# Two score streams of an attention kernel 15 slots apart in place of 18, with the turned maxima transferred straight into the operand rows

### What is the reference?

```python
def attention(x):                                  # B=8, T=512, E=128, H=16, KVH=8, HD=4
    q = rope((x @ Wq).reshape(B, T, 2 * H, HD)).reshape(B, T, H, 2, HD)
    k = rope((x @ Wk).reshape(B, T, 2 * KVH, HD)).reshape(B, T, KVH, 2, HD)
    v = (x @ Wv).reshape(B, T, KVH, 2 * HD)
    q1, q2 = q[:, :, :, 0], q[:, :, :, 1]
    k1, k2 = repeat(k[:, :, :, 0], 2), repeat(k[:, :, :, 1], 2)
    attn = causal_attn(q1, k1, repeat(v, 2)) - lambda_full * causal_attn(q2, k2, repeat(v, 2))
    return (rms_norm(attn) * rms_w * (1 - LAMBDA_INIT)).reshape(B, T, E) @ Wo
x = layernorm(x + attention(x))
route = softmax(x @ router_w + router_b)           # 8 experts
y = silu(a) * g @ w2[e]                            # a, g = split(x @ w1[e]), e = argmax(route)
out = layernorm(x + y * max(route))
```

### What was edited?

The loop of 306 slots becomes one of 303: beside (g, t) each slot carries (late_g, late_t), which lie 3 slots further on, and everything that belongs to ScalarE's scores and to what follows from them goes by the late pair. So ScalarE's scores of a superstep come 15 slots behind VectorE's, and a slot now pairs units of unlike `CH`, so of unlike part widths. The turn of the maxima stands ahead of the scores of slot 2 in place of behind them. Its result goes from `mturn` straight into the rows of `qd` in four DMAs, in place of two DMAs to DRAM and two back; for that the operand rows are laid out with j outside v. In the per-batch chain the places of `wo`, `norm`, `turn_x1`, `router`, `chances`, `rank` and of the jobs `stats`, `choose`, `chance` and `place` move up by some slots for batches 0 to 5.

```diff
+EARLY = NC * LAG - 15
+SLOTS = [divmod(n, NC) + divmod(n + EARLY, NC) for n in range(NC * PHASES - EARLY)]
...
-PAIR_USES = [(2, "turn_max", 1), (4, "turn_ot", 3)]
+MAX_SLOT, OT_SLOT = 2, 4
...
-CHAIN = {"turn_attn": (8, 8), "wo": (9, 8), "norm": (10, 3), "turn_x1": (10, 8), "router": (11, 2),
-         "chances": (11, 6), "rank": (12, 2), "sort": (12, 6)}
+CHAIN = {"turn_attn": (8, 8), "wo": (9, 4), "norm": (9, 8), "turn_x1": (10, 3), "router": (10, 8),
+         "chances": (11, 3), "rank": (11, 7), "sort": (12, 6)}
...
-JOBS = {"weigh": (6, 10, 3), "guess": (7, 4, 5), "stats": (9, 17, 6), "choose": (11, 9, 8), "chance": (12, 0, 2),
-        "place": (12, 8, 3)}
+JOBS = {"weigh": (6, 10, 3), "guess": (7, 4, 5), "stats": (9, 10, 6), "choose": (11, 2, 8), "chance": (11, 10, 2),
+        "place": (12, 2, 3)}
...
+def first_uses(g, t):
+    return [("turn_max", g - 1)] if t == MAX_SLOT and 0 <= g - 1 < NS else []
...
-            def max_out(s):
+            def max_rows(s):
                 wait(sp, s_sfree, ST_OUT[ST_NO["turn_max", s]])
-                for j in range(2):
-                    sp.dma_start(max_rows[s, :, :, :, j].rearrange("r k v q l -> (r k v) q l"),
-                                 mturn[:, L * j:L * j + L]).then_inc(s_mw, 16)
-
-            def max_in(s):
-                wait(sp, s_mw, 32 * (s + 1))
                 for r in range(2):
                     lo = group_of(s, r) + KROWS
-                    sp.dma_start(qd[lo:lo + MAXROWS, s % 2].rearrange("p v j t -> p (v j t)"),
-                                 max_rows[s, r].rearrange("k v j q l -> k (v j q l)")).then_inc(s_mrow[s % SUPER], 16)
+                    for j in range(2):
+                        sp.dma_start(qd[lo:lo + MAXROWS, s % 2, j].rearrange("p v t -> p (v t)"),
+                                     mturn[48 * r:48 * r + 48, L * j:L * j + L]).then_inc(s_mrow[s % SUPER], 16)
...
+            for g, t, late_g, late_t in SLOTS:
+                s = late_g - LAG
+                for name, n in first_uses(g, t):
+                    use(name, n)
+                for h in range(2):
+                    scores(g, t, s, late_t, h)
+                for name, n in uses(g, t, late_g, late_t):
+                    use(name, n)
+                if 0 <= s < NS:
+                    for step in PV_AT.get(late_t, []):
+                        pv(s, step)
+                if 0 <= s - 1 < NS:
+                    for step in PV_TAIL_AT.get(late_t, []):
+                        pv(s - 1, step)
...
                 if name == "turn_max":
-                    wait(act, s_mw, 32 * n)
+                    if n:
+                        wait(act, s_mrow[(n - 1) % SUPER], MAXED * ((n - 1) // SUPER + 1))
```

More of the change, by code:

```diff
@@ L158, in chain_at, with uses @@
     return None
-def uses(g, t):
+def first_uses(g, t):
+    return [("turn_max", g - 1)] if t == MAX_SLOT and 0 <= g - 1 < NS else []
+def uses(g, t, late_g, late_t):
     found = []
-    for slot, name, lag in PAIR_USES:
-        if slot == t and 0 <= g - lag < NS and (name, g - lag) not in TAIL_NO:
-            found.append((name, g - lag))
+    if late_t == OT_SLOT and 0 <= late_g - LAG - 1 < NS - 1:
+        found.append(("turn_ot", late_g - LAG - 1))
     for slot, name, lag in BATCH_USES:
@@ L171, in uses @@
     for name in CHAIN_USES:
-        b = chain_at(name, g, t)
+        b = chain_at(name, late_g, late_t)
         if b is not None:
@@ L181, in rings @@
     nat_at, st_at = [], []
[L182 to L202, removed]
+    for g, t, late_g, late_t in SLOTS:
+        if g < NS:
+            for u in (2 * t, 2 * t + 1):
+                nat["max", g, u] = len(nat_at)
+                nat_out += 1
+                nat_at.append(nat_out)
+        for name, n in first_uses(g, t):
+            st[name, n] = len(st_at)
+            st_out += 1
+            st_at.append(st_out)
+        if 0 <= late_g - LAG < NS:
+            for u in (2 * late_t, 2 * late_t + 1):
+                st["exp", late_g - LAG, u] = len(st_at)
+                st_out += 1
+                st_at.append(st_out)
+        for name, n in uses(g, t, late_g, late_t):
+            if name in FOR_DVE:
+                nat[name, n] = len(nat_at)
+                nat_out += 1
+                nat_at.append(nat_out)
+            else:
+                st[name, n] = len(st_at)
+                st_out += 4 if name == "v" else 1
+                st_at.append(st_out)
     return nat, st, nat_at, st_at
@@ L223, in build @@
         qk_parts = nc.dram_tensor("qk_parts", (B, 2, 2, SUPER * 2, TERMS, HD // 2, 4, T), BF16).ap()
-        max_rows = nc.dram_tensor("max_rows", (NS, 2, 3, 2, 2, NB, L), BF16).ap()
         x_sorted = nc.dram_tensor("x_sorted", (SORTED_ROWS, XW), F32).ap()
@@ L392, in build @@
         s_msp = sem("s_msp")
-        s_mw = sem("s_mw")
         s_mrow = [sem(f"s_mrow{i}") for i in range(SUPER)]
@@ L518, in build @@
         LOADED = 16 * 2
-        MAXED = 16 * 2
+        MAXED = 16 * 4
         @block.sync
         def _(sp):
-            def max_out(s):
+            def max_rows(s):
                 wait(sp, s_sfree, ST_OUT[ST_NO["turn_max", s]])
-                for j in range(2):
-                    sp.dma_start(max_rows[s, :, :, :, j].rearrange("r k v q l -> (r k v) q l"),
-                                 mturn[:, L * j:L * j + L]).then_inc(s_mw, 16)
-            def max_in(s):
-                wait(sp, s_mw, 32 * (s + 1))
                 for r in range(2):
                     lo = group_of(s, r) + KROWS
-                    sp.dma_start(qd[lo:lo + MAXROWS, s % 2].rearrange("p v j t -> p (v j t)"),
-                                 max_rows[s, r].rearrange("k v j q l -> k (v j q l)")).then_inc(s_mrow[s % SUPER], 16)
+                    for j in range(2):
+                        sp.dma_start(qd[lo:lo + MAXROWS, s % 2, j].rearrange("p v t -> p (v t)"),
+                                     mturn[48 * r:48 * r + 48, L * j:L * j + L]).then_inc(s_mrow[s % SUPER], 16)
             sp.dma_start(xt_s[:, :], xT[:, 0]).then_inc(s_xt, 16)
@@ L561, in _ @@
                 if 0 <= g - 1 < NS:
-                    max_out(g - 1)
-                    max_in(g - 1)
+                    max_rows(g - 1)
                 for a in range(2):
@@ L645, in nat_part @@
                 for c in range(2):
-                    m = pe.matmul(bk[L * c:L * c + L, cols], qd[lo:lo + KROWS, s % 2, second, c, L * n:L * n + L],
-                                  kd[lo:lo + KROWS, s % 2, second, c, 0:keys],
+                    m = pe.matmul(bk[L * c:L * c + L, cols], qd[lo:lo + KROWS, s % 2, c, second, L * n:L * n + L],
+                                  kd[lo:lo + KROWS, s % 2, c, second, 0:keys],
                                   start=False, stop=True, skip_group_check=True)
@@ L665, in st_part, with order_of, scores @@
                     m = pe.matmul(bk[L * c:L * c + L, cols],
-                                  kd[lo:lo + KROWS + MAXROWS, s % 2, second, c, L * n:L * n + L],
-                                  qd[lo:lo + KROWS + MAXROWS, s % 2, second, c, queries],
+                                  kd[lo:lo + KROWS + MAXROWS, s % 2, c, second, L * n:L * n + L],
+                                  qd[lo:lo + KROWS + MAXROWS, s % 2, c, second, queries],
                                   start=False, stop=True, skip_group_check=True)
                 return m
[L671 to L675, removed]
+            def order_of(i):
+                return [0] if i == 0 else [1] if i == NB else [0, 1] if 2 * i > NB else [1, 0]
+            def scores(g, t, s, late_t, h):
+                u, v = 2 * t + h, 2 * late_t + h
+                first, then = order_of(CH[t]) if g < NS else [], order_of(CH[late_t]) if 0 <= s < NS else []
+                if first:
                     if u == 0:
@@ L680, in scores @@
                     nat_mask(g, u)
-                if has_st:
-                    s = g - LAG
-                    if u == 0:
+                if then:
+                    if v == 0:
                         wait(pe, s_mrow[s % SUPER], MAXED * (s // SUPER + 1))
[L685 to L691, removed]
+                    st_wait(pe, ST_NO["exp", s, v])
+                    st_mask(s, v)
+                for k in range(2):
+                    if k < len(first):
+                        m = nat_part(g, u, first[k])
+                        if k == len(first) - 1:
                             m.then_inc(s_nat, 1)
-                    if has_st:
-                        m = st_part(g - LAG, u, second)
-                        if second == order[-1]:
+                    if k < len(then):
+                        m = st_part(s, v, then[k])
+                        if k == len(then) - 1:
                             m.then_inc(s_st, 1)
@@ L990, in _ @@
             nc.scalar.activation(lam_d[:, 2:4], lam_d[:, 0:2], ACT.Exp).then_inc(s_lexp, 1)
[L992 to L1003, removed]
+            for g, t, late_g, late_t in SLOTS:
+                s = late_g - LAG
```

(61 more changed lines are left out.)

### What does the profiler show before the change?

How to read it: one execution, slowest core, us unless ns; L and a number is a source line. 1 busy time by engine, 2 the same in 40 slices (tenths; PEclk the granted TensorE clock), 3 DMA queues, 4 the chain that set the end, 5 groups by cost and what they waited for, 6 DMA issues and landing times.

```text
span 641.5 us, 29739 instructions
## 1 busy us (share of the span) xinstructions
PE 573.1 (89%) x12409; PEld 323.8 (50%) x12409; DVE 516.0 (80%) x1285; ACT 425.5 (66%) x896; POOL 311.5 (49%) x509
## 2 busy tenths in 40 slices
PE   3299999999999998999999899999998789699982
PEld 0144444444443454444445444444444678599972
DVE  2287899998997899899989989999965598566662
ACT  1202889888886897887889788888788335244431
POOL 3322132562555385655638565531536135455674
PEclk9755999999997999998999999999999899699997
DMA  3523313311331332133133113312006752655570
GB/s 121 170 60 104 97 33 82 104 50 36 88 105 39 100 95 63 50 89 105 41 94 109 53 50 91 89 45 58 25 12 230 222 151 82 197 193 193 185 249 21
DMA packets 44486, 63.86 MB, mean 100 GB/s; under 512 B 13440, under 2 KB 35584, under 8 KB 44080
## 3 DMA queue, kind: packets, MB, share of 16 engines
q1 hardware_dynamic: 38816, 54.38, 28.7%
q0 software_dynamic: 2272, 4.69, 2.0%
q10 hardware_dynamic: 3264, 2.89, 1.5%
HBM read 43.88 MB, written 21.65 MB: 102 GB/s over the span
## 4 chain that ended last, share of the span: by engine, by line
PE 55%; DVE 28%; issue 6%; DMA 5%; POOL 3%; ACT 2%; SPq 1%; ACTq 0%; POOLq 0%; DVEq 0%
DVE mr L1327 17%; PE bank L712 14%; PE bank L646 9%; PE bank L628 8%; PE bank L838 7%; PE bank L720 3%; PE bank L851 3%; PE bank L723 2%; PE bank L749 2%; PE bank L665 1%; PE bank L759 1%; DVE rl L1313 1%; DMA rope<-in_c_rope 1%; DMA x_sorted<-x_all,pos_u 1%; PE bank L730 1%
## 5 line engine op out<-in xcount | busy, mean ns | idle before, releaser
L1327 DVE TENSOR_REDUCE mr<-bank 128x8 f32<-128x512 f32 x576 | 368.6, 680 | 44.7 <-PE bank L646 41.1
L909 ACT ACTIVATE work<-bank 128x512 f32<-128x512 f32 x576 | 314.0, 602 | 64.0 <-PE bank L665 61.5
L646 PE MATMUL bank<-kd,qd 24*64 24x192 bf16 (+7 forms) x2048 | 172.9, 296 | 0.0
L712 PE MATMUL bank<-work,v_aug 128*32 128x512 f32 (+7 forms) x2048 | 172.7, 421 | 0.0
L628 PEld LDWEIGHTS bank<-bits 32*64 32x64 bf16 x4608 | 78.3, 105 | 182.5 <-DVE mr L1327 130.8
L665 PE MATMUL bank<-qd,kd 27*64 27x128 bf16 (+7 forms) x2048 | 162.6, 287 | 0.0
L628 PE MATMUL bank<-bits 32*64 32x64 bf16 (+2 forms) x4608 | 132.4, 213 | 28.2 <-DVE mr L1327 14.3
L838 PE MATMUL bank<-xr,wbuf 128*128 128x256 f32 (+1 forms) x368 | 76.9, 364 | 4.4 <-DVE xr L1582 3.8
L1086 POOL CAST msplit<-mt 128x32 bf16<-128x32 f32 x32 | 6.8, 211 | 135.7 <-DVE mt L1337 135.6
L838 PEld LDWEIGHTS bank<-xr,wbuf 128*128 128x128 f32 x368 | 63.8, 200 | 12.8 <-DVE xr L1582 4.9
L712 PEld LDWEIGHTS bank<-work,v_aug 128*32 128x32 f32 x2048 | 45.4, 108 | 47.4 <-ACT work L909 17.3
(11 more groups left out here) (182 smaller groups left out, 621.6 us busy)
## 6 DMA issues: line engine op xcount, KB each, us to landing
wbuf<-in_w SPq DMA_DIRECT2D x23, 768.0 KB, 4.5
qk_parts<-parts SPq DMA_DIRECT2D x90, 128.0 KB
kd<-qk_parts SPq DMA_DIRECT2D x64, 96.0 KB
qd<-qk_parts SPq DMA_DIRECT2D x64, 96.0 KB
x_sorted<-in_c_pad SPq DMA_DIRECT2D x9, 390.0 KB, 4.3
xr<-x_sorted SPq DMA_DIRECT2D x16, 130.0 KB, 3.5
xt_s<-in_xT SPq DMA_DIRECT2D x8, 256.0 KB, 3.8
xn<-in_x SPq DMA_DIRECT2D x7, 256.0 KB, 3.8
```

The source lines that it names most:

```text
L646: m = pe.matmul(bk[L * c:L * c + L, cols], qd[lo:lo + KROWS, s % 2, second, c, L * n:L * n + L], kd[lo:lo + KROWS, s % 2, second, c, 0:key ...
L712: m = pe.matmul(pv_b[32 * t:32 * t + 32, L * kb:T], v_aug[:, vb, kv + v, kb, :], cols, start=kb == 0, stop=True, skip_group_check=True)
L909: nc.scalar.activation(prob[:, pos, r, :], st_b[no % ST_RING][:, :], ACT.Exp, scale=HD ** -0.5).then_inc(s_sfree, 1)
L1327: V.tensor_reduce(mr[:, s % 2, u % 2, i, i:i + NB], nat_b[no % NAT_RING][:, :].rearrange("p (n t) -> p n t", t=L), AX.X, ALU.max)\
```

### How long did it take before?

| | |
|---|---|
| median of 3 runs | 645.61 us (645.49 to 648.43) |
| the profiled execution | 643.34 us, span of its trace 641.5 us |
| busy over the span | TensorE 573.1, VectorE 516.0, ScalarE 425.5, GpSimd 311.5 us |

### What was expected?

TensorE and VectorE were taken to share the limit, busy 96% and 93% from 200 to 472 us. The sum was 645.6 - 4.3 (saved slots) + 0.5 (unlike scores) = 641.8 us, range 638.5 to 646.5 us.

### Did it help?

Change in run time: +1.6%.

The changed kernel took 659.88 us, median of 10 runs (651.59 to 676.87); the kernel before took 648.40 us in the same session (10 runs, 642.42 to 656.99). The ratio is 1.0161, 95% interval 1.0106 to 1.0216: 1.6% slower. The forecast was 641.8 us, and the range, 638.5 to 646.5 us, did not hold the time. The profiled execution took 670.44 us, span 668.6 us. Executions of one kernel differ in how long TensorE is held at half clock, and this one was held long; so what follows compares stretches at a full clock, and the clock by itself.

What follows compares the result with a forecast made beforehand.

Steps and rivals of the forecast that it cites:

- The size of a saved slot: Slot train between head and feed-forward: turning three slots of each single kind into three double ones saves 1.45 us each, 4.3 us.
- The third price, 1.52 us: Slots with both VectorE's and ScalarE's scores: 270 of them run to 470.4 us, 1.52 us each.
- "up to 1 us" for unlike scores side by side: On TensorE: scores of unlike widths side by side may give back up to 1 us; 0.5 us in the sum.
- Units of unlike width side by side: Rival in the experiments, double slots on TensorE: unlike units cost the time, four supersteps staying at 56.4 us or more.
- sharing TensorE's rows between the two kinds of scores: Rival in the experiments: waiting for the same rows costs the 1.13 us; four times as many such slots give about 60.3 us.
- the maxima arrive in time: Turned maxima: rows in place near 231 us, against 232.3 us when the new slot wants them.
- The slower case named in the prediction, late transfers: Four transfers late in most of 32 phases: 0.3 us of TensorE stall each costs 9.6 us; slower had chance 0.14.
- the feed-forward start moves up with ScalarE's slots: End of loop: chain to the first feed-forward matmul, at 500.75 us, moves up; needed for the 4.3 us to count fully.

### Why was the prediction wrong?

**The main cause.** The change lengthened the double slots (those with scores of both kinds), by 0.03 us on average, and the prediction had held them fixed. At a full clock four supersteps, 36 double slots, take 56.87 us in place of 55.75 us. Measured over the 27 supersteps from the fourth on, it is 8.6 us: they took 376.2 us in a run with the same double slots and all at a full clock, and 370.8 us before, of which 3.2 us came from two stretches at half clock. The three saved slots are worth about half of that.

**The size of a saved slot: about right.** The prediction priced a slot with one kind of scores at 1.61 or 1.36 us and a double one at 1.52 us, and so three moved slots at 4.3 us. Counted along VectorE's 288 slots, which both kernels have, what goes is three of ScalarE's slots at the end. With the job that delayed the end of the loop put back, ScalarE's last 15 slots took 20.3 us at a full clock, where 18 took 24.5 us: 4.2 us. That the two numbers meet is partly luck, since the price of 1.61 us came from slots at half clock (0.50 from 31 to 61 us before). The third price, 1.52 us, was an average over the double slots of the old schedule, and was taken over for the new one as if it did not hang on what stands beside what. That is the step that failed; "up to 1 us" for unlike scores side by side, 0.5 us in the sum, was its only allowance, where 8.6 us were measured.

**What lengthened the double slots.** TensorE takes the pieces in the order of the program, and VectorE's ring has 3 banks, one and a half slots. In the kernel before, the projections of k and v and the turned maxima stood in slot 2, which has no PV step (a product of ScalarE's exponentials with v), and the second half of k beside a PV step of 64 columns. The change moved the PV steps by 3 slots and left the projections, with the GpSimd work that belongs to them, where they were: slot 2 then holds a PV step too, and the second half of k meets one of 320 columns. TensorE falls behind and VectorE waits for it: in four supersteps it stands for 5.25 us in place of 3.88 us (56.87 less 51.62 us busy, 55.75 less 51.87 us).

Two runs carry this. With 15 slots, the old places of the per-batch chain, and the projections with their GpSimd work moved along by the same 3 slots, four supersteps at a full clock took 55.89 us, 0.14 us above the kernel before, although the early turn, the new transfer and units of unlike width side by side were all in it. Without that move three of its supersteps took 45.66 us in place of 42.81 us; but 1.84 of these 2.85 us lie in one slot in which VectorE had waited for GpSimd, and the changed kernel, with its moved chain, does not have that wait. And with the second half of k taken from the slot with 320 columns to one with 64, that slot fell from 2.06 to 1.20 us and its superstep by 0.75 us. For v alone the same reasoning fell: taken out of its slot of 2.87 us it left 2.07 us there, and more than the 0.8 us came back in its neighbours. So which of the projections costs what is shown for half of k only. With k and v moved, about 0.6 us per four supersteps stayed above the kernel before; in what parts the early turn, the other projections and the chain hold them was not settled, and the changed kernel with its new chain and all projections moved along was not run.

Two rivals are small. Units of unlike width side by side show no cost of their own: where TensorE waited for nothing, the score matmuls of a slot took 0.49 us with unlike and 0.48 us with like units. And sharing TensorE's rows between the two kinds of scores in 6 of 9 slots, in place of 3 of 18, brought four supersteps from 56.87 to 57.5 us, where a cost that made up the whole loss would have brought them to 60.3 us.

**The clock: left out.** The prediction took every slot at the clock of the old trace. Leaving out the executions that were held at half clock longest, the changed kernel spent 98.8 us at half clock on average (7 executions) and the kernel before 88.6 us (26 executions). At 0.25 to 0.335 us of time per us, the slopes over the executions of the kernel before and of the changed one, that is an estimated 2.6 to 3.4 us. Whether the change itself makes the clock fall more often is not shown. The mean times of these executions, 657.6 and 647.3 us, differ by 10.3 us. The parts found are 8.6 us of longer double slots, up to 3.4 us of clock, 1 us at the end of the loop, and 4.2 us saved: 8.8 us; 1.5 us or more are not placed.

**The transfer: in time, as forecast.** The forecast that the maxima arrive in time held: the four transfers were issued by 220.22 us and the scores that read them began at 222.80 us, and TensorE never waited for them in that trace. The slower case named in the prediction, late transfers, is not what happened. With 18 slots and only the transfer and the early turn changed the ratio was 1.0030 (0.9984 to 1.0077); four supersteps took up to 0.5 us longer, so the early turn need not be free.

**The end of the loop: half right.** That the feed-forward start moves up with ScalarE's slots was right in substance. What was missed is that an earlier place for a batch's last VectorE job set 4 us of layout steps between the last two row maxima, so TensorE stood for 3.0 us, and in that trace the remaining slots ran at half clock. With that job put back for the one batch, that stand was gone and the slots ran at a full clock, but the feed-forward stage then began 2.0 us later behind the last score, as it waits for the layout, and the time did not fall (ratio 1.0259, 1.0145 to 1.0373).

### What carries over to other kernels?

An average cost of a slot is the price of a schedule, not of a slot: before shifting one stream of an interleaved loop, list what each engine has in every slot afterwards, and look for slots where the in-order engine gets two long pieces while its ring is short. Whatever was placed relative to the shifted stream must be shifted with it, or placed anew, and the gain at the ends (here 4 us) has to be set against a loss that recurs in every period. Small jobs on one engine have places too: three steps of 0.2 us cost 1.25 us per batch beside GpSimd's products, and TensorE stood for 3 us where they drew 4 us of further steps ahead of the last result of a chain.

### What did the runs show of the hardware?

Some of VectorE's short steps stand still beside GpSimd's. With three steps that finish a token's place in expert order run during GpSimd's four products (1.24 us each), a product of two SBUF operands took 0.77 us in place of 0.18 us and a cast from SBUF to SBUF 1.23 us in place of 0.16 us, each up to the end of a GpSimd instruction, while a reduction between them kept its 0.17 us. The Trainium skill, in SBUF — State Buffer, section "SBUF: two separate sides", says that the two engines share one pair of ports under an exclusive lock which is held for a whole instruction; this trace agrees, by these numbers.

TensorE can be busy throughout in the records and yet be granted half its clock. In the changed kernel, at the start of the double slots:

```profile
58.00:72.00 14.00, 14.00 (x247) 6.38 (x241) 8.16 (x16) 8.32 (x18) 4.40 (x8) 0.50 0.28 74
```

The superstep of double slots from 59.8 us took 19.5 us, where the same superstep took 14.6 us before, with about half of it at 2.4 GHz. And at the end of the loop the clock fell from 2.4 to 1.2 GHz 2.2 us after a stand of 3.0 us, and stayed there for 24 us of work without a gap in the records. So executions of one and the same kernel, with mean clocks of 0.883 to 0.935, lay between 651.6 and 676.9 us, and a difference of one per cent between two kernels needs its stretches compared at one clock.
